# Each exponential of attention stands two steps behind its minimum in ScalarE's program instead of one

### What does this kernel compute?

```python
q = (x @ Wq.T).reshape(B, S, G, rep, D)
k = (x @ Wk.T).reshape(B, S, G, D)
v = (x @ Wv.T).reshape(B, S, G, D)
scores = jnp.einsum('bqgrd,bkgd->bgrqk', q, k) * scale + bias   # bias: -slope*sqrt(i-j), -inf above the diagonal
attn = jax.nn.softmax(scores, axis=-1)
o = jnp.einsum('bgrqk,bkgd->bqgrd', attn, v).reshape(B, S, Hd)
```

### What was edited?

The exponentials that ScalarE did at the end of step s for the pieces of step s-1 it now does at the end of step s for the pieces of step s-2. Copies, minima, scores, transposes and products stand where they stood.

```diff
     pairs = [Pair(n) for n in range(PAIRS)]
     TR, PR, XR = 3, 10, 2
     LEAD = HALVES
+    EXP_LAG = 2
...
                         if DRAINER[b] == "A":
                             copy(n, b)
-                        if n or b:
-                            after(pieces_of(n * BLOCKS + b - 1))
+                        if n or b >= EXP_LAG:
+                            after(pieces_of(n * BLOCKS + b - EXP_LAG))
```

### What did one profiled run look like?

One profiled execution on the slowest core, in us unless ns is written; L12 is line 12 of the kernel. 1 busy time (PEld: TensorE's weight loads), 2 busy tenths in 40 slices (PEclk: granted clock), 3 DMA queues, 4 the chain that ended last, 5 costly groups with the idle time before them and its releaser, 6 DMA issues. The chain is left out here.

```text
span 2200.2 us, 49942 instructions
## 1 busy us (share of the span) xinstructions
PE 1936.1 (88%) x17520; PEld 1372.8 (62%) x17521; DVE 1518.8 (69%) x3313; ACT 1219.8 (55%) x2287; POOL 412.5 (19%) x556
## 2 busy tenths in 40 slices
PE   2999599999999999999999999779954999999996
PEld 0555378777777787877877778635542555555553
DVE  3554288888888888887888888657756555555554
ACT  1222288888888888888888888601115222222221
POOL 0000000000000000000000000000001566666664
PEclk7999699999999999999999999989955999999998
DMA  7453412111121211111212111066663344444454
GB/s 259 153 162 115 126 38 53 46 48 47 28 69 28 66 28 47 48 47 28 66 28 67 43 32 28 11 199 223 226 223 84 65 83 78 80 79 83 78 80 61
DMA packets 121529, 184.58 MB, mean 84 GB/s; under 512 B 20620, under 2 KB 72972, under 8 KB 118552
## 3 DMA queue, kind: packets, MB, share of 16 engines
q1 hardware_dynamic: 78072, 97.48, 15.9%
q0 software_dynamic: 22528, 46.75, 11.5%
q10 hardware_dynamic: 20736, 37.76, 4.8%
HBM read 116.63 MB, written 65.30 MB: 83 GB/s over the span
## 5 line engine op out<-in xcount | busy, mean ns | idle before, releaser
L669 ACT ACTIVATE a_xs<-a_xs,a_mn 128x1664 f32<-128x1664 f32 (+15 forms) x512 | 614.5, 1202 | 97.6 <-DVE a_mn L620 96.1
L746 PE MATMUL a_t<-a_idn,a_xs 128*128 128x128 f32 x4352 | 632.5, 277 | 14.5 <-ACT a_rt L691 9.9
L620 DVE CUSTOM_DVE_ANT_0 a_xs<-a_s,a_dist 128x1024 f32<-128x1024 f32 (+7 forms) x512 | 503.4, 987 | 188.8 <-PE a_s L721 185.9
L746 PEld LDWEIGHTS a_t<-a_idn,a_xs 128*128 128x128 f32 x4352 | 496.7, 141 | 126.7 <-issue 32.3
L721 PE MATMUL a_s<-a_kp,a_qp 128*128 128x512 f32 (+3 forms) x1280 | 448.4, 416 | 52.2 <-DVE a_mn L620 33.1
L685 ACT ACTIVATE a_pt<-a_t 128x512 f32<-128x512 f32 x704 | 398.3, 589 | 79.8 <-PE a_t L746 79.1
L630 DVE COPY a_pt<-a_t 128x512 f32<-128x512 f32 x384 | 264.0, 687 | 43.1 <-PE a_t L746 42.8
L758 PE MATMUL a_o<-a_pt,v_all 128*32 128x128 f32 x8704 | 290.7, 275 | 0.0
L586 POOL COPY a_recw<-a_rec 128x256 f32<-128x256 f32 x64 | 25.7, 402 | 1311.8 <-DVE a_rec L636 1311.8
L721 PEld LDWEIGHTS a_s<-a_kp,a_qp 128*128 128x128 f32 x1280 | 205.1, 192 | 79.6 <-DVE a_mn L620 59.9
L758 PEld LDWEIGHTS a_o<-a_pt,v_all 128*32 128x32 f32 x8704 | 221.9, 109 | 48.9 <-issue 37.1
(11 more groups left out here) (145 smaller groups left out, 1724.7 us busy)
## 6 DMA issues: line engine op xcount, KB each, us to landing
a_qp<-q_dram SPq DMA_DIRECT2D x256, 128.0 KB, 3.2
p_xt<-x SPq DMA_DIRECT2D x32, 256.0 KB, 3.2
q_dram<-p_hi ACTq DMA_DIRECT2D x32, 256.0 KB, 2.5
q_dram<-p_lo ACTq DMA_DIRECT2D x32, 256.0 KB, 2.8
a_kp<-k_dram SPq DMA_DIRECT2D x32, 256.0 KB, 5.6
o_dram<-a_os POOLq DMA_DIRECT2D x128, 64.0 KB, 1.8
g_ot<-o_dram SPq DMA_DIRECT2D x32, 256.0 KB, 4.0
g_xt<-x SPq DMA_DIRECT2D x32, 256.0 KB, 2.8
```

The source lines that it names most:

```text
L620: nc.vector.tensor_tensor_reduce(out=xs[:, n % XR, r, row:row + b - a], in0=sp_ps[hs % 2][:, 0:b - a], in1=dst[:, off + a:off + b], scale= ...
L669: nc.scalar.activation(xs[:, n % XR, r, a:b], xs[:, n % XR, r, a:b], ACT.Exp, scale=-1.0, bias=mn[:, n % XR, r, 1 + small:2 + small], accu ...
L746: last = nc.tensor.transpose(bank(n, b)[:, r * P:(r + 1) * P], xs[:, n % XR, r, b * P:(b + 1) * P], idn[:])
```

### How long did it take before?

| | before |
|---|---|
| median of 3 runs | 2206.84 us (2202.53 to 2206.88) |
| profiled execution, its own time | 2202.01 us |
| span of the profile | 2200.2 us |
| TensorE busy | 1936.1 us, 88% |
| TensorE weight load busy | 1372.8 us, 62% |
| VectorE busy | 1518.8 us, 69% |
| ScalarE busy | 1219.8 us, 55% |
| GpSimd busy | 412.5 us, 19% |

### Faster or slower?

Change in run time: -1.2%.

The changed kernel takes 2178.27 us (median of 4 runs, 2176.58 to 2183.63) against 2206.26 us (4 runs, 2202.53 to 2206.88): 28.0 us less, ratio 0.9881, 95% interval 0.986 to 0.9901. The forecast was 2193 us in a range of 2176 to 2209 us: the side was right and the time lies in the range, but the gain was twice the forecast 14 us.

What follows compares the result with a forecast made beforehand. TensorE was taken to bound steady attention; its 20.7 us in 1000 of waits for ScalarE over some 1150 us gave a 24 us ceiling, about 14 us of it taken: 2207 - 14 = 2193 us, range 2176 to 2209 us.

Steps and rivals of the forecast that it cites:

- TensorE sets the pace in attention: Steady attention: TensorE is busy 285.4 us of 300 at full clock; only its idle 14.6 us, about 5%, can be had.
- ScalarE's waits for minima vanish: Attention's exponentials: 66.3 us in 1000 of waits nearly vanish, paying only where TensorE waits for a bank ScalarE frees late.
- The ceiling is 24 us: Steady attention, some 1150 us: TensorE's waits for late banks, 20.7 us in 1000, cap the gain at 24 us.
- this discount: Steady attention: about 14 us taken, as some freed time shows again as waits for minima, 26.1 us in 1000.
- The clearest case is the reciprocals' bank: ScalarE's order in a pair: the reciprocals' drain, behind the fourth big exponential of 1.80 us, now comes ahead of it.
- Copies that now stand behind a big exponential: Copies 6, 9, 12, 15: TensorE may wait 0.3 us more in 64 pairs, giving 2226 us; slower had chance 0.12.

### Why was the prediction right in its side and half its size?

The main cause is that ScalarE no longer waits for minima with a big exponential in hand. Before, it waited 66.3 us in 1000 (300 to 1300 us of the trace, in the steady part of attention) for VectorE's minima (the negated row maxima that an exponential takes as its bias), ahead of exponentials of up to 2.0 us, and the drains behind them in its program held PSUM banks that TensorE wanted. With each exponential two steps behind its minimum those waits are gone from this stretch; TensorE's waits for ScalarE fell from 20.7 to 1.5 us in 1000, attention, from its first closing normalisation to its last, from 1125.3 to 1100.0 us, and the kernel from 2206.26 to 2178.27 us.

- **TensorE sets the pace in attention, and only its idle time, 5%, can be had.** Right. In 1000 us its idle time fell from 48.7 (1000 less 951.27 busy) to 29.8 us (less 970.18), at a granted clock of 1.00, full speed, in both. A small part of the gain came out of what had been recorded as busy time, as told below.
- **ScalarE's waits for minima vanish, and pay only where TensorE waits for ScalarE.** Right in the main. The gain is greatest, 1.15 us for a pair of query blocks, where the exponentials are widest (2048 columns) and TensorE's waits for ScalarE are longest; but 0.29 and 0.12 us a pair were gained at 1536 and 1408 columns too, where the kernel before lists no such wait. ScalarE's order is what hands a wait on to the drain: in the timeline of before the drain of the reciprocals' bank (the transposed reciprocals of the softmax sums) started at 1170.51 us, at the end of the 1.80 us exponential ahead of it, which had itself waited 0.23 us for its minimum. The Trainium skill (PSUM — Partial Sum Buffer, "Engine vs sequencer instructions") states that the queues of ScalarE, VectorE and GpSimd are strictly first in, first out. By that, the trace agrees.
- **The ceiling is 24 us (20.7 us in 1000 of TensorE's waits for ScalarE, over 1150 us), of which 14 are taken, since part of the freed time shows again as waits for minima.** This is the step that failed. From the first normalisation to the last TensorE waited 77 times and 29.0 us for minima, before and after, so nothing was given back; the forecast had no row for this discount. The ceiling itself was a little low. Over that stretch the same 14196 matmuls are recorded in both traces, and the 25.3 us gained are 20.8 us less idle time of TensorE (53.9 and 33.1 us) and 4.5 us less busy time (1071.42 and 1066.92 us). So part of the waiting had stood in the busy time, and the list of waits did not hold all of it. The timed gain of 28.0 us is 2.7 us above that of attention; the kernel before alone spread over 8.7 us in 25 runs (2201.26 to 2209.91), and against the median of those 25 runs, 2205.7 us, the gain is 27.4 us.
- **The clearest case is the reciprocals' bank, whose drain comes ahead of the fourth head's big exponential.** Wrong as a reason with a price of its own. With that exponential alone set back by a step, TensorE's 9.7 us in 1000 of waits for this drain were gone and the kernel took 2205.18 us against 2205.7 us, ratio 1.0 (0.9989 to 1.001). The sum of the rows held only for all at once. With the third head's big exponential alone set back the 9.1 us ahead of the reciprocals' transposes went, the wait for their drain rose to 19.9 us, and 3.6 us were gained (2202.11 us). With both set back neither wait was left and 17.3 us were gained (2187.83 us). ScalarE's lateness is handed on from the third exponential to the drain behind the fourth: a cure of one leaves or moves the wait to the other, and the two must be cured together. The other six, set back without these two, gave 8.5 us (2197.23 us), which is what was missing to the whole; the wait ahead of the reciprocals' transposes, behind the third exponential, rose from 9.1 to 15.7 us meanwhile.
- **Copies that now stand behind a big exponential may hold TensorE up, at 0.3 us in each of 64 pairs, to 2226 us.** It happened, but far smaller. The 1.5 us in 1000 that are left in the list of TensorE's waits for ScalarE are seven waits of 0.2 us, one in each pair of query blocks with exponentials of 2048 columns (their width falls to 1152 over eight pairs), and each is for the copy of step 15, which stands behind the fourth big exponential and the first small one, as foreseen. In no width does the change lose more than 0.01 us a pair.

From the changed kernel, TensorE and then ScalarE (start, duration, instruction, idle time before):

```profile
836.58 0.66 PE L747 MATMUL a_t<-a_idn,a_xs 128*128 128x128 f32 x4 [0.21 <-ACT a_pt L686]
```

```profile
833.56 2.01 ACT L670 ACTIVATE a_xs<-a_xs,a_mn 128x2048 f32<-128x2048 f32 x1
...
835.55 0.40 ACT L670 ACTIVATE a_xs<-a_xs,a_mn 128x128 f32<-128x128 f32 x1
...
835.93 0.59 ACT L686 ACTIVATE a_pt<-a_t 128x512 f32<-128x512 f32 x1
```

Slack (a minimum ready in time) and order (the copy ahead of the big exponential) changed together in this change. With scores and minima a step earlier and ScalarE's program as before, the waits for minima were gone too and the kernel took 2157.08 us (ratio 0.9758 to 0.9801). So slack is enough to end them without the new order. With ScalarE's new order but scores and minima a step later, the kernel took 2208.93 us (1.001 to 1.0029), no gain. That is not proof that the order is worth nothing: TensorE's waits for ScalarE were only 4.3 us in 1000, and the pairs of the four greatest widths were 0.12 to 0.30 us faster than before, while those of the four smallest were 0.18 to 0.57 us slower. Both kernels moved TensorE's and VectorE's work as well, so how the gain of the change divides between slack and order is not settled. That the earlier minima lie 0.06 to 0.23 us a pair behind the change at the three greatest widths, though they also free TensorE of its waits for minima, is another sign that the order adds something there.

### What carries over to other kernels?

When an engine waits for its input while it holds up short drains behind it in its queue, set that work back (or its input forward) by a step if the result is needed much later, and do so at once for the pieces that share a stretch of the queue: here two neighbours among a pair's eight exponentials gave 0.5 us (within the noise) and 3.6 us when set back alone and 17.3 us together, and all eight 28.0 us. Price such a change by the sum of the bound engine's waits on the late one, taken together (here 20.7 us in 1000, or 23.3 us over an attention that became 25.3 us shorter), and don't discount it for other waits without a row that ties them to it. Where a producer's place in the program can move as well, look at what stands ahead of it there: moving scores and minima forward by a step instead freed TensorE of 26 us in 1000 of another wait as well and gained 48.6 us.

### What did the runs show of the hardware that was not expected?

Part of a wait of TensorE can stand in its busy time. The same wait for the reciprocals' drain, in the kernel before, is 1.01 us long in the weight loads' rows and 0.75 us in the matmuls' rows, since the record of the last matmul ahead of it ends 0.26 us later than that of the last weight load:

```profile
846.88 0.42 PEld L746 LDWEIGHTS a_t<-a_idn,a_xs 128*128 128x128 f32 x4 [1.01 <-ACT a_rt L691]
846.88 0.66 PE L746 MATMUL a_t<-a_idn,a_xs 128*128 128x128 f32 x4 [0.75 <-ACT a_rt L691]
```

With the fourth big exponential alone set back by a step, the stretch from the first normalisation to the last was as long as before (1125.4 and 1125.3 us) with the same 14196 matmuls, and yet TensorE's busy time rose from 1071.42 to 1077.32 us. With ScalarE's new order and the scores and minima a step later it was busier than before while the kernel was slower. The stretch from 300 to 1300 us of the kernel before, of the latter, and of the changed one:

```profile
300.00:1300.00 1000.00, 951.27 (x12546) 783.42 (x12547) 824.01 (x1778) 867.88 (x1561) 81.25 (x166) 1.00 0.18 45
```

```profile
300.00:1300.00 1000.00, 960.05 (x12523) 779.80 (x12523) 831.85 (x1770) 880.54 (x1548) 80.84 (x166) 1.00 0.18 45
```

```profile
300.00:1300.00 1000.00, 970.18 (x12872) 804.19 (x12870) 841.94 (x1822) 887.30 (x1595) 83.45 (x170) 1.00 0.18 46
```

The second busy time, that of the weight loads, puts the three in the order of their speed (779.80, 783.42, 804.19 us), as the counts of instructions do; that of the matmuls does not. The Trainium skill (Perfetto Trace Analysis, "Identifying the Most-Contended Engine") says that the busy share of matmuls is no good measure of how close TensorE is to its limit, and that the busy share of weight loads is a better one. By that, the trace agrees.
